# Flamingo block on eight cores: the opening's stacking picks spread over its slots, the second sequence's key split moved from VectorE to ScalarE and GpSimd, and unread TensorE products moved behind the last four maximum products

## What was changed

In the opening the picks 3 to 11 come one a slot in slots 0 to 8, where before three stood ahead of the opening, three in slot 0 and three in slot 3. The preparation of sequence 1 goes to the slots 9 to 19 instead of 5 to 13, and the transposes of the fourth group of weights to slot 13, into another bank, where before they and a wait for their copy stood ahead of the first maximum product. The three subtractions that leave sequence 1's keys less their high part are made by GpSimd; ScalarE makes one more copy of each key piece (to k_rest) for them. VectorE's last steps on sequence 1's query (rest, placing) go behind the split of the maxima, to slot 19. The DMA queue takes sequence 1's query after the context of sequence 2, and reads the keys back part by part. The wait for all preparation of sequence 1, and the unread products, move from the maximum products 20 to 29 (one each) to 26 to 29 (two each). Only the maximum product that takes the bank `first_ps` still waits for the small outputs.

```diff
--- before.py
+++ after.py
@@ -616,12 +616,13 @@
                 return [(b - 1, VALUES - 1)] if b > lo else []
             return [(b, (s - GROUP - 1) // GROUP)]
 
-        SUMS, RUNNING = 1, 14 if masked else 20
+        SUMS, RUNNING = 1, 14 if masked else 26
 
 
         STACKS = PAIRS // 2 * len(COLS)
-        OPENING_PREP = (5, 6, 7, 8, 9, 10, 11, 12, 13)
-        BO_SCALED, OPENING_LESS = 6, (9, 10, 11)
+        OPENING_PICK = range(0, STACKS - len(COLS))
+        OPENING_PREP = (9, 10, 11, 12, 14, 16, 17, 18, 19)
+        OPENING_WEIGHTS, BO_SCALED, OPENING_QUERY = 13, 20, 19
 
         def maxima_at(b, s):
 
@@ -726,14 +727,15 @@
                     for part in WHOLE_K:
                         xs.await_k_written(sp, 0, (part,))
                         xs.read_k(sp, 0, slice(PAIRS // 2, PAIRS), xs.k_in[0], (part,))
-                    xs.write_q(sp, 1)
                     xs.spread_ones(sp, 0)
-                    xs.read_q(sp, 1)
                     sp.wait_ge(xs.prep_out, PREP + 3)
                     xs.load_ctx(sp, A, 2)
+                    xs.write_q(sp, 1)
+                    xs.read_q(sp, 1)
                     xs.write_k(sp, 1, k_parts)
-                    xs.await_k_written(sp, 1)
-                    xs.read_k(sp, 1, slice(0, PAIRS), xs.k_in[1])
+                    for part in WHOLE_K:
+                        xs.await_k_written(sp, 1, (part,))
+                        xs.read_k(sp, 1, slice(0, PAIRS), xs.k_in[1], (part,))
 
                 if layer == 0:
                     first.load_weights(sp, A, 0)
@@ -778,13 +780,24 @@
                     pool.wait_ge(xs.xn_out, n + 1)
                     nc.gpsimd.tensor_tensor(sh.x[:, n - lo, :], sh.x[:, n - lo, :], bo[:, :], ALU.add).then_inc(xs.bo_added, 1)
 
+                def rest_and_low(n):
+
+                    for j, (c0, w) in enumerate(COLS):
+                        pool.wait_ge(xs.prep_out, n * PREP + 4 + j)
+                        nc.gpsimd.tensor_tensor(k_rest[:, c0:c0 + w], k_rest[:, c0:c0 + w], k_parts[:, 0, c0:c0 + w],
+                                                ALU.subtract).then_inc(xs.rest_out, 1)
+                    for j, (c0, w) in enumerate(COLS):
+                        pool.wait_ge(xs.mid_out, n * 3 + j + 1)
+                        nc.gpsimd.tensor_tensor(k_parts[:, 2, c0:c0 + w], k_rest[:, c0:c0 + w], k_parts[:, 1, c0:c0 + w],
+                                                ALU.subtract).then_inc(xs.low_out, 1)
+
                 if layer == 0:
                     first.make(nc, pool)
                     root(0)
                     root(1)
                     first.make_pick_k(nc, pool)
                     low(0)
-                    low(1)
+                    rest_and_low(1)
                     pool.wait_ge(bo_scaled, 1)
                     add_bo(0)
                     add_bo(1)
@@ -814,7 +827,7 @@
                         after(pe, xs.prep_out, n * PREP + m - 2)
                         if (n, m) == (1, 0):
                             pe.wait_ge(first.stack_out, STACKS)
-                        if m >= 6:
+                        if m >= 6 and n == 0:
                             pe.wait_ge(xs.rest_out, n * 3 + m - 5)
                     else:
                         act_bank_free(("prep", n, m))
@@ -862,7 +875,7 @@
                         pe.wait_ge(xs.max_out, n * MAXES + i + 1)
                     elif k >= 0:
                         pe.wait_ge(small_out, small_at[dve_ring[k]] + 1)
-                    elif layer == 0:
+                    elif layer == 0 and dve_bank(use) is first_ps:
                         pe.wait_ge(small_out, len(first_uses))
 
                 def small_read(use):
@@ -898,11 +911,12 @@
                 def in_opening(s):
 
                     at = s - HALF
-                    if at in (0, 3):
-                        for k in range(6 + at, 9 + at):
-                            stack_pick(k)
+                    if at in OPENING_PICK:
+                        stack_pick(len(COLS) + at)
                     if at in OPENING_PREP:
                         prep(1, OPENING_PREP.index(at))
+                    if at == OPENING_WEIGHTS:
+                        first.turn_weights(nc, pe, 3, [o_ps])
 
                 def max_piece(n, i):
 
@@ -1004,7 +1018,7 @@
                             if not runs(b) and i >= RUNNING:
                                 if layer == 0:
                                     pe.wait_ge(xs.prep_out, 2 * PREP)
-                                keep_running(nc, sh, act_ps[2], 1)
+                                keep_running(nc, sh, act_ps[2], 2 if layer == 0 else 1)
                         if layer == 0 and b < lo:
                             in_opening(s)
                         if runs(b):
@@ -1054,10 +1068,6 @@
                     xs.pick_q(nc, pe, dve_ps[1:3], 0)
                     stack_pick(2)
                     q_product(1)
-                    for k in range(3, 6):
-                        stack_pick(k)
-                    first.turn_weights(nc, pe, 3, weight_banks)
-                    pe.wait_ge(first.w_out, 4)
                 for b in range(lo - 1, hi):
                     turn(b)
                 values(hi - 1, VALUES - 1)
@@ -1079,6 +1089,9 @@
                             act.wait_ge(xs.low_out, n * 3)
                             ins = nc.scalar.copy(k_rest[:, c0:c0 + w], bank[:, 0:w])
                         else:
+                            if n > 0:
+                                act.wait_ge(xs.low_out, n * 3)
+                                nc.scalar.copy(k_rest[:, c0:c0 + w], bank[:, 0:w])
                             if m == 3 and n > 0:
                                 xs.await_k_written(act, n - 1)
                             ins = nc.scalar.copy(k_parts[:, 0, c0:c0 + w], bank[:, 0:w])
@@ -1159,19 +1172,21 @@
                     stack_copy(0)
                     stack_copy(1)
                     xs.place_q_act(nc, act, dve_ps[1], 0, 0)
-                    for k in range(2, 6):
+                    first.gates(nc, act)
+                    for k in range(2, STACKS):
                         stack_copy(k)
-                    first.copy_weights(nc, act, 3, weight_banks)
-                    first.gates(nc, act)
-                    for k in range(6, STACKS):
-                        stack_copy(k)
-                    for m in range(3):
+                    for m in range(4):
                         prep(1, m)
+                    first.copy_weights(nc, act, 3, [o_ps])
                     act.wait_ge(first.sided, 2)
-                    for m in range(3, PREP):
+                    for m in (4, 5):
                         prep(1, m)
-                        for j in {4: (0,), 5: (1, 2)}.get(m, ()):
-                            middle(1, j)
+                    middle(1, 0)
+                    middle(1, 1)
+                    prep(1, 6)
+                    middle(1, 2)
+                    prep(1, 7)
+                    prep(1, 8)
                 for b in range(lo - 1, hi):
                     turn(b)
                 out_sums(hi - 1)
@@ -1245,8 +1260,9 @@
                         dve.wait_ge(bo_in, 16)
                         dve.wait_ge(first.tanhed, 1)
                         nc.vector.tensor_scalar(bo[:, :], bo[:, :], tanh_g, None, ALU.mult).then_inc(bo_scaled, 1)
-                    if at in OPENING_LESS:
-                        k_less_high(1, OPENING_LESS.index(at))
+                    if at == OPENING_QUERY:
+                        split_q_rest(1)
+                        xs.split_q_place(nc, dve, chains["query"], 1)
 
                 def out_divide(n):
 
@@ -1343,8 +1359,6 @@
                     copy_xnT(1)
                     xs.place_q_dve(nc, dve, dve_ps[2], 0, 1)
                     split_q(1)
-                    split_q_rest(1)
-                    xs.split_q_place(nc, dve, chains["query"], 1)
                 for b in range(lo - 1, hi):
                     turn(b)
                 out_divide(hi - 1)
```

## What the kernel has to compute

```python
# x (32, 100, 128), ctx_1024 (32, 1444, 128); HEADS = 16, HEAD_DIM = 8
q = (x1 @ wq.T).reshape(b, n, HEADS, HEAD_DIM).transpose(0, 2, 1, 3)
k = (x2 @ wk.T).reshape(b, m, HEADS, HEAD_DIM).transpose(0, 2, 1, 3)
v = (x2 @ wv.T).reshape(b, m, HEADS, HEAD_DIM).transpose(0, 2, 1, 3)
dots = jnp.einsum('bhnd,bhmd->bhnm', q, k) * SCALE
attn = jax.nn.softmax(dots, axis=-1)
out = jnp.einsum('bhnm,bhmd->bhnd', attn, v)
out = out.transpose(0, 2, 1, 3).reshape(b, n, DIM)
return out @ wo.T + bo
```

## The kernel as it stood

| | before |
|---|---|
| median of 3 runs | 638.49 us (638.28 to 705.97) |
| profiled execution, its own time | 637.54 us |
| its span on the slowest core | 635.8 us |
| spans of the eight cores | 634.7 to 635.8 us |
| granted TensorE clock, mean | 0.965 to 0.968 |
| granted clock in every stretch from 0 to 140 us | 1.00 |
| busy share TensorE, VectorE, ScalarE, GpSimd | 93%, 71%, 61%, 30% |
| TensorE busy in 28 to 48 us | 18.67 of 20 us |
| VectorE busy in 28 to 48 us | 17.13 of 20 us |
| ScalarE busy in 28 to 48 us | 10.14 of 20 us |
| TensorE busy in 52 to 64 us | 12.00 of 12 us |

### One profiled run, no edit

How to read it: one execution, slowest core, us unless ns; L and a number is a source line. 1 busy time by engine, 2 the same in 40 slices (tenths; PEclk the granted TensorE clock), 3 DMA queues, 4 the chain that set the end, 5 groups by cost and what they waited for, 6 DMA issues and landing times. The chain is left out here.

```text
span 635.8 us, 14594 instructions; the slowest of 8 cores (634.7 to 635.8 us)
## 1 busy us (share of the span) xinstructions
PE 588.2 (93%) x5228; PEld 378.9 (60%) x5228; DVE 452.2 (71%) x1309; ACT 386.6 (61%) x964; POOL 189.5 (30%) x258
## 2 busy tenths in 40 slices
PE   3999999999998699999996899999999996998998
PEld 2655565655645466766754366666666653557977
DVE  4599888888872488888887987778798843773322
ACT  2757676677767277777772076666666773564641
POOL 6323305114042176676663023033000001800000
PEclk9999999999999699999995799999999998898999
DMA  5559471493646200000001022803700001700000
GB/s 141 121 140 181 87 184 51 115 241 71 172 92 169 42 2 1 3 2 2 2 2 47 1 77 59 179 4 89 174 11 2 2 2 40 227 2 1 1 2 13
DMA packets 30114, 43.80 MB, mean 69 GB/s; under 512 B 10504, under 2 KB 17552, under 8 KB 30042
## 3 DMA queue, kind: packets, MB, share of 16 engines
q1 hardware_dynamic: 29090, 42.54, 27.8%
q10 hardware_dynamic: 952, 0.32, 0.2%
HBM read 33.01 MB, written 9.44 MB: 67 GB/s over the span
## 5 line engine op out<-in xcount | busy, mean ns | idle before, releaser
L1122 ACT ACTIVATE x_probs<-x_act_ps 128x400 f32<-128x400 f32 (+1 forms) x384 | 177.6, 505 | 70.2 <-PE x_act_ps L952 65.6
L919 PE MATMUL x_dve_ps<-x_k_st,x_q_st 96*100 96x512 bf16 (+1 forms) x384 | 144.6, 384 | 7.7 <-DVE x_o_ps L1182 2.9
L1193 DVE CUSTOM_DVE_ANT_0 x_piece_masked<-x_dve_ps,x_mask_q 100x512 bf16<-100x512 f32 (+1 forms) x192 | 116.5, 656 | 24.2 <-PE x_dve_ps L919 21.6
L952 PE MATMUL x_act_ps<-x_q_st,x_k_st 102*128 102x200 bf16 (+1 forms) x768 | 127.9, 250 | 1.9 <-ACT x_probs L1122 1.2
L1196 DVE TENSOR_REDUCE x_max_parts<-x_dve_ps 100x1 f32<-100x512 f32 (+1 forms) x192 | 115.0, 652 | 19.0 <-PE x_dve_ps L919 16.9
L952 PEld LDWEIGHTS x_act_ps<-x_q_st,x_k_st 102*128 102x128 bf16 (+1 forms) x768 | 68.3, 98 | 61.8 <-ACT x_probs L1122 10.9
L966 PE MATMUL x_o_ps<-x_probs,x_v 128*18 128x200 f32 x1536 | 79.3, 335 | 2.2 <-ACT x_probs L1122 1.9
L948 PE MATMUL x_act_ps<-x_mask_k,ident_bf 128*128 128x400 bf16 x192 | 64.4, 335 | 0.7 <-ACT x_q_st L1113 0.7
L919 PEld LDWEIGHTS x_dve_ps<-x_k_st,x_q_st 96*100 96x100 bf16 x384 | 47.9, 125 | 26.3 <-DVE x_max_parts L1193 11.4
L966 PEld LDWEIGHTS x_o_ps<-x_probs,x_v 128*18 128x18 f32 x1536 | 38.0, 97 | 32.3 <-ACT x_probs L1122 16.9
L1572 POOL TENSOR_TENSOR cell_probs<-cell_probs,cell_sums 100x400 f32<-100x400 f32 x48 | 40.9, 852 | 35.5 <-DVE cell_sums L1779 35.5
(11 more groups left out here) (281 smaller groups left out, 1007.2 us busy)
## 6 DMA issues: line engine op xcount, KB each, us to landing
x_k_st<-x_k_dram SPq DMA_DIRECT2D x42, 361.0 KB, 7.4
x_k_dram<-x_k_parts SPq DMA_DIRECT2D x21, 361.0 KB, 5.4
x_ctx_raw<-in_ctx SPq DMA_DIRECT2D x8, 704.0 KB
moe_w<-in_L_ffn_w SPq DMA_DIRECT2D x1, 2048.0 KB, 10.6
x_q_st<-x_q_dram SPq DMA_DIRECT2D x36, 50.0 KB, 2.2
x_k_st<-x_k_dram SPq DMA_DIRECT2D x6, 180.5 KB, 4.4
x_q_dram<-x_q_par SPq DMA_DIRECT2D x6, 150.0 KB, 2.0
x_k_dram<-x_k_parts SPq DMA_DIRECT2D x3, 180.5 KB, 2.8
```

Source lines behind the costliest of these rows:

```text
L919: nc.tensor.matmul(dve_bank(("max", n, i))[0:S, 0:w], q_st[r][0:SPLIT, h // 2, (h % 2) * S:(h % 2) * S + S], k_st[r][0:SPLIT, h // 2, c0:c ...
L952: mm = nc.tensor.matmul(out[:, t * 2 * S:(t + 1) * 2 * S], k_st[r][0:FOLD, pair0 + t, ch * P:ch * P + k], q_st[r][0:FOLD, pair0 + t, :], s ...
L1122: nc.scalar.activation(probs[i % (2 * GROUP)][0:k, :], act_bank(("exp", n, i))[0:k, 0:4 * S], ACT.Exp, scale=SCALE).then_inc(xs.exp_out, 1)
L1193: nc.vector.tensor_tensor_reduce(piece_masked[:, i % 2, 0:w], piece, mask_q[:, c0:c0 + w], 1.0, LEAST, ALU.add, ALU.max, max_parts[:, h, j ...
```

## Expected

The prediction took VectorE's path to the split maxima to bound the opening; of some 4.3 us gained there, about 1.5 us would last to the end, giving 637.0 us, range 635.0 to 639.2 us.

## Measured

The edit cost 2.6% of the run time.

| | before | changed |
|---|---|---|
| median | 638.41 us (4 runs, 638.28 to 705.97) | 654.73 us (4 runs, 654.32 to 656.19) |
| ratio to before | | 1.0261, 95% interval 1.0243 to 1.0279: slower |
| spans of the eight cores in the profile | 634.7 to 635.8 us | 646.5 to 652.6 us |
| first maximum product of sequence 0 (slowest core of each profile) | 28.21 us | 25.95 us |
| VectorE begins the split of the maxima | 46.53 us | 42.36 us |

The kernel is 16.3 us slower. The opening itself went about as forecast; most of the loss shows at one instruction, the first maximum product of sequence 1, 13 to 14 us later on the slowest core.

What follows compares the result with a forecast made beforehand.

Steps and rivals of the forecast that it cites:

- VectorE could split the maxima some 4.3 us earlier: Opening: three subtractions fewer on VectorE (1.9 us) and an earlier first maximum product together bring the split some 4.3 us forward.
- 25.8 was forecast: Opening, TensorE: first maximum product near 25.8 us instead of 28.21, without three picks, weights and 0.68 us idle ahead.
- Most of this will not reach the end; the products of the split maxima at about 46.5 us: Opening: picks and preparation are only moved, so the products of the split maxima come at about 46.5 us, from 47.94.
- the forecast had the wait until 45.7: Opening, maximum product 26: TensorE waits for ScalarE's value copies until about 45.7 us.
- The sum is about 1.5 us, and it should last to the end: Whole kernel: the opening's gain of about 1.5 us lasts to the end, since TensorE is full from 52 to 64 us.
- Keys written some 3 us later; if TensorE waits 3 us, 640.0 us: Rival, sequence 1's first maximum product: keys written after their query, some 3 us later; a 3 us wait gives 640.0 us.
- 7.3 us is the median of one read: Sequence 1's keys: after about 4.1 us to DRAM, reading them back was put at 7.3 us or more.
- The clock: named as a rival, but as an effect of fewer unread products: Rival, opening: fewer unread products lower the granted clock there, with the same effect as the late keys (640.0 us).

## Afterwards

### Why the prediction was wrong

The prediction was 637.0 us, within 635.0 to 639.2, with a chance of 0.01 for slower by over 2%; the kernel took 654.73 us, 16.3 us more than before.

**The main cause.** The first maximum product of sequence 1 waits for its keys: 12.7 us on the slowest core, 9.0 to 12.7 over all. They come late because the DMA queue, which works in order, now stands at the write of sequence 1's query until 49.3 us, then waits for that write and issues six reads until 56.0 us, before it writes keys that were ready at 46.3. The kernel before with nothing but these two parts (query's last steps in slot 19, query ahead of the keys in the queue) took 654.14 us against 638.53; the changed kernel with the whole way of the query put back (made ahead of the opening, written and read ahead of the context) took 640.33 against 638.52.

**"VectorE could split the maxima some 4.3 us earlier": right.** The split began at 42.36 us instead of 46.53, 4.2 us earlier, with the first product at 25.95 us (25.8 was forecast), and VectorE took 1.9 us less from its first maximum to the split (16.0 against 17.9), as the three subtractions taken away should give. These times compare the slowest core of each profile; core by core the split came 3.5 to 5.4 us earlier.

**"Most of this will not reach the end; the products of the split maxima at about 46.5 us": right, and partly for another reason.** They came at 46.76 us, 1.2 us earlier than before on the slowest cores and 1.6 in the mean over like cores. ScalarE's last value copy ended at 45.22 us (the forecast had the wait until 45.7), and the unread products followed. But VectorE's split had itself grown: its small steps of 0.17 us took 0.61 to 1.08 us while GpSimd subtracted keys, and its result was the last to be awaited (0.28 us). By these rows it would have been done about 3 us earlier without that, and the unread products behind the value copies would have set the time; no run tried it.

**"The sum is about 1.5 us, and it should last to the end": the step that failed.** It failed twice. First, VectorE's last three steps on the query, 1.24 us, were moved right behind the split, and the forecast gave them no term. From the products of the split maxima to the point where TensorE was ready for sequence 1's first maximum product the kernel before took 16.3 us, the changed one 18.2 and, with the query made ahead of the opening again, 16.5 to 16.7. So the opening's gain was used up before the wait for the keys: like cores came to that point from 0.6 us earlier to 1.4 us later than before. Second, and far larger, the chain of the keys made TensorE wait there for 9.0 to 12.7 us. With the query's way put back the opening's gain was about 1 us and lasted to the cell. That TensorE was full from 52 to 64 us in the kernel before said nothing on how much time was left to a transfer that ran beside it.

**"Keys written some 3 us later; if TensorE waits 3 us, 640.0 us": the right rival, far too small.** The writes began at 56.0 us instead of 39.8, 16 us later, and the keys were read back from 62.4 instead of 47.2. The time to spare was small: in the kernel before the last key read landed at 60.6 to 63.0 us by core, 1.2 to 3.1 us ahead of the product that needs it. The way back was mis-sized too: 7.3 us is the median of one read, while the six took 13.4 us in the kernel before from the first one's issue to the last one's landing (47.2 to 60.6 us on core 0), and 15.2 in the changed one. Left out were three things that rows of the kernel before and the diff showed: the query would be ready only behind the split in slot 19, the queue waits for the query's write before it reads, and the six reads take 3.7 us and more to issue. The sum needed was one along the queue. With the times that the changed kernel then showed it is 49.3 (query ready and its write issued), 1.9 (that write landed), 4.8 (its reads issued), 6.4 (the keys' first part written and landed), 15.2 (the six reads issued and landed), which gives 77.6.

**The clock: named as a rival, but as an effect of fewer unread products.** That didn't occur: the granted clock stayed at 1.00 up to 66 us. It fell in the wait instead, to 0.50, and stayed there until about 84 us. With the wait filled with unread products it stayed at 1.00 on four cores, and those took 2.3 us less from the product to the cell than the changed kernel did; the kernel's own time did not move (655.31 us). The Trainium skill, on the page "TensorE: Matmul & The Clock Gate", section "HAM oscillation — how this bites in real kernels", describes products that start at the lower clock after a wait for a DMA. The trace agrees: the pair of exponential products took 0.54 us behind the wait and 0.34 ahead of it.

**What the experiments got wrong.** Putting the keys ahead of the query saved 10.7 us and moved the wait onto the query (644.01 us), and so it was with the early query behind the keys (644.07). Making only the query early left 1.5 to 4.6 us of wait (643.28). Only the old way in both, early and ahead of the context, frees the product, since it needs keys and query. That run was expected at 636.5 to 638.5 us and took 640.33: the last 1.8 us go with a lower granted clock behind the cell (from 530 to 600 us 0.85 instead of 0.90), whose cause stays open.

### What to carry to other kernels

Follow each in-order DMA queue through its waits, entry by entry, when a producer moves: an entry that waits for a late producer holds up all behind it, and the cost is the whole chain of write, landing, issue and landing again, not the delay of the producer. A profile in which a transfer ends nobody's wait doesn't show how much slack it has; work out the time at which it lands and the time at which it is needed, and compare: here they were 1.2 to 3.1 us apart, and the landing moved by 11 to 17. Look also at what moved work now stands in front of: 1.24 us of VectorE steps put between two maxima cost TensorE about 1.5 us. A wait of TensorE can cost more or less than its length, since the clock can fall in it. With the query made early and the keys first in the queue, a core that waited 4.0 us and lost the full clock ended 4.7 us behind one that waited 2.5 us and kept it. Two cores that waited 1.9 and 2.1 us at full clock, with only the keys moved first, took 2 us less from the product to the cell than the kernel before, so that the wait was made up there.

### What was not expected of the hardware

VectorE's steps on 100x8 elements took 0.17 us each in the kernel before and 0.61, 1.08, 1.08 and 0.90 us in the changed one, all within 42.57 to 46.35 us, while GpSimd ran tensor_tensor subtractions on the keys until 46.32 us; the step that began after those, at 46.38, took 0.17 us again. Each of the four slow steps ended 0.02 to 0.03 us behind a GpSimd subtraction. The maxima, which read PSUM, kept their 0.58 to 0.69 us beside the same kind of GpSimd work. The Trainium skill, on the page "SBUF — State Buffer", section "Who interferes with whom", states that VectorE and GpSimd share a port pair as an exclusive lock, that a VectorE instruction with two inputs in SBUF contends with a GpSimd instruction that reads SBUF, and that tensor_scalar can. The trace agrees: the steps waited out GpSimd's, which took 0.98 to 1.16 us each.

A write of 150 KB for the query landed 9.8 us after its issue when it stood behind six key reads of 361 KB, and 1.9 us after it in the changed kernel, where no such reads stood ahead.

The arrival of the same keys varied from 72.7 to 77.6 us between the cores of the changed kernel and from 74.0 to 79.3 us in the run with the wait filled, though on each core the same instructions move the same bytes; the slowest core sets the time.
